# First expert layer of a two-layer model: the first bias leaves two TensorE products for a ScalarE read-out

## The diff under test

The bias is loaded once and turned by TensorE to one column of 128 for each expert and block of 128 channels (`b1T`). The products with `sel` are gone and the first weight product of each block starts the sum. ScalarE now reads each block of 128x256 by itself, with relu and its bias column, to fp32 in on-chip memory (`f1`, two buffers), and then forms `hh` from `f1` in one instruction of 1024 elements. VectorE forms `hl` from `f1` and `hh`. TensorE's hidden(i+2) now waits for the four read-outs of tile i only, and its first instruction waits for the late loads.

```diff
-        b1f, b1s = sb("b1f", [64, P]), sb("b1s", [P, P], F16)
-        sel = sb("sel", [P, E * FC], F16)
+        b1f, b1T = sb("b1f", [E * FC, P]), sb("b1T", [P, E * FC])
+        f1 = [sb(f"f1{k}", [P, FC, TS]) for k in range(2)]
...
-                A(b1s[0:64], b1f[:], ACT.Copy, scale=W1S).then_inc(s_hi, 1)
+                act.wait_ge(s_bt, 1)
+                A(b1T[:], bank[3][:, 0:E * FC], ACT.Copy, scale=XW).then_inc(s_hi, 1)
...
-                for i in range(NTS):
+                def biased(i):
+                    e = act.value_load(expert[chunk_of[i]][0:1, i - base[chunk_of[i]]:i - base[chunk_of[i]] + 1], min_val=0, max_val=E - 1)
                     act.wait_ge(s_h, i + 1)
+                    if i >= 2:
+                        act.wait_ge(s_hl, i - 1)
+                    for c in range(FC):
+                        at0 = 1024 + 1024 * (i % 2) + c * TS
+                        ins = A(f1[i % 2][:, c], psum[:, at0:at0 + TS], ACT.Relu, bias=b1T[:, bass.ds(e * FC + c, 1)])
+                    ins.then_inc(s_f, 1)
+
+                def high_hidden(i):
+                    act.wait_ge(s_f, i + 1)
                     if i >= 3:
                         act.wait_ge(s_y, i - 2)
-                    A(hh[i % 3][:].rearrange("p c n -> p (c n)"), psum[:, 1024 + 1024 * (i % 2):2048 + 1024 * (i % 2)],
-                      ACT.Relu).then_inc(s_hh, 1)
+                    A(hh[i % 3][:].rearrange("p c n -> p (c n)"), f1[i % 2][:].rearrange("p c n -> p (c n)"), ACT.Copy
+                      ).then_inc(s_hh, 1)
+
+                for i in range(NTS):
+                    biased(i)
+                    high_hidden(i)
...
+                pe.wait_ge(s_p2, 16 * n_late)
+                pe.transpose(bank[3][:, 0:E * FC], b1f[:], ident[0:E * FC, 0:E * FC]).then_inc(s_bt, 1)
                 pe.wait_ge(s_lo, 1)
...
                     if i >= 2:
-                        pe.wait_ge(s_hl, i - 1)
+                        pe.wait_ge(s_f, i - 1)
...
-                        pe.matmul(psum[:, at0:at0 + 2 * TS].rearrange("p (c n) -> p c n", c=2), b1s[:],
-                                  sel[:, bass.ds(e * FC + c0, 2)].unsqueeze(2).broadcast_to([P, 2, TS]),
-                                  start=True, stop=False)
                         for c in (c0, c0 + 1):
...
-                            pe.matmul(o, w1h[:, bass.ds(e, 1), w], xh, start=False, stop=False)
+                            pe.matmul(o, w1h[:, bass.ds(e, 1), w], xh, start=True, stop=False)
...
-                    V.scalar_tensor_tensor(hl[i % 3][:].rearrange("p c n -> p (c n)"),
-                                           psum[:, 1024 + 1024 * (i % 2):2048 + 1024 * (i % 2)], 0.0,
-                                           hh[i % 3][:].rearrange("p c n -> p (c n)"), ALU.max, ALU.subtract
-                                           ).then_inc(s_hl, 1)
+                    V.tensor_tensor(hl[i % 3][:], f1[i % 2][:], hh[i % 3][:], ALU.subtract).then_inc(s_hl, 1)
```

More of the change, by code:

```diff
@@ L1088, in top2_experts @@
         rth, rtl = sb("rth", [P, E], F16), sb("rtl", [P, E], F16)
-        b1f, b1s = sb("b1f", [64, P]), sb("b1s", [P, P], F16)
-        sel = sb("sel", [P, E * FC], F16)
+        b1f, b1T = sb("b1f", [E * FC, P]), sb("b1T", [P, E * FC])
+        f1 = [sb(f"f1{k}", [P, FC, TS]) for k in range(2)]
+        s_f, s_bt = g["semaphores"](ctx, "e_f", "e_bt")
         b2f = sb("b2f", [33, E, D])
@@ L1138, in top2_experts @@
         s_out = g["semaphores"](ctx, *[f"e_out{k}" for k in range(NO)])
-        n_late, n_consts = 6, 11 + 2 * len(CT)
+        n_late, n_consts = 5, 9 + 2 * len(CT)
         groups = [(c, t) for c, (lo, hi) in enumerate(CHUNKS) for t in range(lo // GT, hi // GT)]
@@ L1154, in _ @@
                 weights.load(sp)
-                for r in (0, 32):
-                    sp.dma_start(b1f[r:r + 32], a["L0_ffn_b1"].rearrange("e (c q) -> (e c) q", q=P)).then_inc(s_p2, 16)
+                sp.dma_start(b1f[:], a["L0_ffn_b1"].rearrange("e (c q) -> (e c) q", q=P)).then_inc(s_p2, 16)
                 sp.wait_ge(s_c, 1)
@@ L1208, in _ @@
                 V.memset(b2p[:], 0.0).then_inc(s_c, 1)
-                V.memset(b1s[:], 0.0).then_inc(s_c, 1)
-                V.memset(sel[:], 0.0).then_inc(s_c, 1)
                 V.memset(hs_row[:], XW).then_inc(s_c, 1)
@@ L1216, in _ @@
                 V.memset(ones[:], 1.0).then_inc(s_c, 1)
-                n = 10
+                n = 8
                 for c in range(len(CT)):
@@ L1348, in _ @@
                 gates(1)
-                for i in range(NTS):
+                act.wait_ge(s_owner, len(CT))
+                def biased(i):
+                    e = act.value_load(expert[chunk_of[i]][0:1, i - base[chunk_of[i]]:i - base[chunk_of[i]] + 1], min_val=0, max_val=E - 1)
                     act.wait_ge(s_h, i + 1)
+                    if i >= 2:
[6 more added lines that the diff above has]
+                    act.wait_ge(s_f, i + 1)
                     if i >= 3:
                         act.wait_ge(s_y, i - 2)
-                    A(hh[i % 3][:].rearrange("p c n -> p (c n)"), psum[:, 1024 + 1024 * (i % 2):2048 + 1024 * (i % 2)],
-                      ACT.Relu).then_inc(s_hh, 1)
+                    A(hh[i % 3][:].rearrange("p c n -> p (c n)"), f1[i % 2][:].rearrange("p c n -> p (c n)"), ACT.Copy
[3 more added lines that the diff above has]
+                    high_hidden(i)
             @block.tensor
             def _(pe):
+                pe.wait_ge(s_p2, 16 * n_late)
+                pe.transpose(bank[3][:, 0:E * FC], b1f[:], ident[0:E * FC, 0:E * FC]).then_inc(s_bt, 1)
                 pe.wait_ge(s_lo, 1)
@@ L1414, in hidden @@
                         at0 = 1024 + 1024 * (i % 2) + c0 * TS
-                        pe.matmul(psum[:, at0:at0 + 2 * TS].rearrange("p (c n) -> p c n", c=2), b1s[:],
-                                  sel[:, bass.ds(e * FC + c0, 2)].unsqueeze(2).broadcast_to([P, 2, TS]),
-                                  start=True, stop=False)
                         for c in (c0, c0 + 1):
                             o, w = psum[:, at0 + (c - c0) * TS:at0 + (c - c0 + 1) * TS], slice(c * P, (c + 1) * P)
-                            pe.matmul(o, w1h[:, bass.ds(e, 1), w], xh, start=False, stop=False)
+                            pe.matmul(o, w1h[:, bass.ds(e, 1), w], xh, start=True, stop=False)
                             pe.matmul(o, w1h[:, bass.ds(e, 1), w], xl, start=False, stop=False)
-                            mm = pe.matmul(o, w1l[:, bass.ds(e, 1), w], xh, start=False, stop=c > c0)
+                            mm = pe.matmul(o, w1l[:, bass.ds(e, 1), w], xh, start=False, stop=True)
                     mm.then_inc(s_h, 1)
@@ L1441, in _ @@
                 pe.wait_ge(s_counted, len(CT))
-                pe.wait_ge(s_lo, 7)
+                pe.wait_ge(s_lo, 5)
                 owners = {}
@@ L1472, in low_biases @@
                     dve.wait_ge(s_hi, 3)
-                    V.scalar_tensor_tensor(b1s[32:64], b1f[32:64], W1S, b1s[32:64], ALU.mult, ALU.subtract).then_inc(s_lo, 1)
                     link(V.scalar_tensor_tensor(b2l[32:33], b2f[32:33], W2S, b2p[32:33], ALU.mult, ALU.subtract))
                     V.tensor_copy(b2p[32:33], b2l[32:33]).then_inc(s_lo, 1)
-                    for r in (0, 32):
-                        i = V.tensor_scalar(sel[r:r + 32], ident[r:r + 32, r:r + 32], XS0, None, ALU.mult)
-                    i.then_inc(s_lo, 1)
                 def image_statistics():
```

## What the kernel has to compute

```python
logits = xf @ router_w                      # D = 128, E = 8
gate_vals, idx = jax.lax.top_k(logits, 2)
gates = jax.nn.softmax(gate_vals, axis=-1)
for e in range(E):
    h = jax.nn.relu(xf @ w1[e] + b1[e]) @ w2[e] + b2[e]     # F = 512
    y = _layernorm(xf + h, gamma[e], beta[e])
    w = jnp.sum(jnp.where(idx == e, gates, 0.0), axis=-1)
    out = out + w[:, None] * y
```

## The kernel as it stood

| what | value |
|---|---|
| kernel before, median of three runs | 1156.45 us |
| the profiled execution | 1151.93 us, span 1150.0 us |
| mean granted TensorE clock over the span | 0.824 |
| PE, DVE, ACT, POOL busy, share of the span | 69%, 64%, 25%, 49% |
| tile stage: first and last ScalarE read-out of `e_hh` | 303.3 us and 543.6 us, 62 in all |
| 340 to 380 us: PE, DVE, POOL busy, granted clock | 31.07, 24.02, 31.08 us, 0.87; 8 tiles |
| 380 to 420 us: PE, DVE, POOL busy, granted clock | 32.25, 23.88, 23.07 us, 0.91; 8 tiles |
| 460 to 500 us: PE, DVE, POOL busy, granted clock | 40.00, 34.73, 11.66 us, 1.00; 12 tiles |
| DVE `e_hl` (L1607), 128x1024 | 62 of 1223 ns, idle before 43.5 us in all, ended by ACT |
| ACT `h` (L1316), 128x512 from on-chip memory to fp16 | 12 of 629 ns |
| 300 to 420 us: PE waiting for the transposed fetch `e_xE` | 18.6 us in 3 waits |

### Its profile

How to read it: one execution, slowest core, us unless ns; L and a number is a source line. 1 busy time by engine, 2 the same in 40 slices (tenths; PEclk the granted TensorE clock), 3 DMA queues, 4 the chain that set the end, 5 groups by cost and what they waited for, 6 DMA issues and landing times.

```text
span 1150.0 us, 21709 instructions
## 1 busy us (share of the span) xinstructions
PE 794.1 (69%) x6311; PEld 601.1 (52%) x6311; DVE 737.1 (64%) x2654; ACT 291.1 (25%) x507; POOL 564.7 (49%) x805
## 2 busy tenths in 40 slices
PE   1895701111686989999004899999999999987780
PEld 1884601111475768888002556566565566655570
DVE  3249547426665768888105788899988997754440
ACT  1342445434121213232001222222222222221120
POOL 3242553770487822232388655667665421115573
PEclk9997555555688989999557889999999998878795
DMA  8960060110177333332311011111111000026760
GB/s 210 328 177 1 1 203 4 35 51 13 30 211 201 91 75 80 80 78 68 101 35 36 24 26 35 45 39 41 44 39 39 26 22 24 26 50 128 195 150 10
DMA packets 146076, 88.37 MB, mean 77 GB/s; under 512 B 73657, under 2 KB 136981, under 8 KB 145471
## 3 DMA queue, kind: packets, MB, share of 16 engines
q1 hardware_dynamic: 122712, 57.95, 19.2%
q0 software_dynamic: 10752, 22.80, 6.6%
q10 hardware_dynamic: 12519, 6.45, 2.5%
HBM read 34.09 MB, written 38.64 MB: 63 GB/s over the span
## 4 chain that ended last, share of the span: by engine, by line
PE 21%; DVE 12%; issue 6%; POOL 5%; DMA 3%; SPq 2%; ACT 1%; ACTq 0%; DVEq 0%; POOLq 0%
PE psum L2118 5%; PE psum L2137 3%; POOL a_got L1886 3%; SPq L1830 2%; DMA a_xT<-a_row 2%; PE psum L2212 1%; PE psum L2223 1%; PE psum L2213 1%; DVE a_xf L2496 1%; DVE a_pz L2429 1%; DVE a_xn L2402 1%; PE psum L2167 1%; PE psum L2270 1%; DVE a_c L2460 1%; DVE a_wl L2466 1%
## 5 line engine op out<-in xcount | busy, mean ns | idle before, releaser
L1252 POOL DMA_INDIRECT rows_in<-h,e_place x96 | 96.1, 1001 | 72.6 <-DVE e_place L1569 45.3
L2118 PE MATMUL psum<-a_qkv,cst 96*96 96x512 f32 x224 | 113.3, 613 | 1.7 <-DVE a_qkv L2411 1.6
L1354 ACT ACTIVATE e_hh<-psum 128x1024 f16<-128x1024 f32 x62 | 63.5, 1024 | 191.3 <-PE psum L1422 188.9
L1910 POOL DMA_INDIRECT rows<-a_row,a_place x48 | 47.9, 998 | 128.1 <-DVE a_place L2533 112.3
L1886 POOL DMA_INDIRECT a_got<-rows_out,h_tok x96 | 95.5, 995 | 28.2 <-issue 16.1
L1607 DVE SCALAR_TENSOR_TENSOR e_hl<-psum,e_hh 128x1024 f16<-128x1024 f32 x62 | 75.8, 1223 | 43.5 <-ACT e_hh L1354 43.4
L1436 PE MATMUL psum<-m_w2h,e_hh 128*128 x496 | 91.9, 221 | 0.0
L1437 PE MATMUL psum<-m_w2l,e_hh 128*128 x496 | 91.8, 221 | 0.0
L1438 PE MATMUL psum<-m_w2h,e_hl 128*128 x496 | 91.7, 221 | 0.0
L2137 PE MATMUL psum<-a_wqkv,a_xnT 128*96 128x512 f32 x128 | 71.2, 684 | 18.2 <-POOL a_row L1951 11.9
L1919 POOL DMA_INDIRECT out_dram<-a_x_og,a_x_r x62 | 60.5, 975 | 39.1 <-DVE a_x_og L2600 22.9
(11 more groups left out here) (410 smaller groups left out, 2508.0 us busy)
## 6 DMA issues: line engine op xcount, KB each, us to landing
rows_in<-nothing SPq DMA_DIRECT2D x1, 7936.0 KB, 35.4
rows_out<-e_og SPq DMA_DIRECT2D x62, 128.0 KB
a_x_r<-rows ACTq DMA_DIRECT2D x31, 132.0 KB, 2.9
img<-in_x_dram SPq DMA_DIRECT2D x2, 1728.0 KB, 8.7
img<-in_x_dram SPq DMA_DIRECT2D x2, 1632.0 KB, 10.1
h_tok<-h_rows SPq DMA_DIRECT2D x1, 3168.0 KB, 15.7
h_rows<-h_tok SPq DMA_DIRECT2D x1, 2112.0 KB
h_tok<-in_txt_dram SPq DMA_DIRECT2D x1, 2048.0 KB, 16.3
```

Source lines behind the costliest of these rows:

```text
L1252: V.indirect_dma_start(rows_in, bass.IndirectOffsetOnAxis(ap=place[:, k, j:j + 1], axis=0), row16[:, j].rearrange("p h d -> p (h d)"), Non ...
L1354: A(hh[i % 3][:].rearrange("p c n -> p (c n)"), psum[:, 1024 + 1024 * (i % 2):2048 + 1024 * (i % 2)], ACT.Relu).then_inc(s_hh, 1)
L2118: pe.matmul(bank[b][0:L2, :], con(m), flat(x), start=True, stop=True).then_inc(s, 1)
```

## A guess before measuring

TensorE set the second half's pace at 3.42 us a tile; after the change the 4.2 us chain would bind, at 3.59 us. Some 36 tiles losing 0.17 us add 6 us, giving 1162.5 us, between 1153 and 1175 us.

## On the chip

Change in run time: +2.6%.

| | time, us |
|---|---|
| kernel before, median of four | 1154.99 (1152.12 to 1157.9) |
| changed kernel, median of four | 1184.44 (1180.59 to 1191.65) |
| ratio, 95% interval | 1.0262 (1.0205 to 1.0319) |

The changed kernel is slower by 29.5 us. Its profiled execution was the longest of the four (1191.65 us, span 1189.8 us), so the stage is read from the trace and the total from the medians.

A forecast was written before the change was run, and what follows sets the result against it.

The forecast's parts named there:

- The direction: Whole kernel: slower by over 0.5%, chance 0.55, against 0.35 for within 0.5% and 0.10 for faster.
- the first mechanism: Second half of the tile stage: ScalarE's added work makes the hidden-to-output chain about 4.2 us, so freed TensorE time becomes waiting.
- The prices of the pieces: Chain of a tile: 256-element read-out 0.38 us plus 0.09 for bias, four about 1.8, copy 1.05, VectorE's difference 1.22 us.
- The handovers of the chain: Between the engines' steps in a tile's chain: handovers add 0.15 us.
- the loss of a tile of the second half: Second half of the tile stage: two tiles take 4.2 + 2.98 us, 3.59 each; 0.17 us lost on some 36, 6 us.
- TensorE's share of two tiles: Second half of the tile stage: hidden(i+2) ends 2.98 us after output(i) starts.
- the first 26 tiles: Early tile stage: about 5 us each, GpSimd's sends and the fetches behind them in front, so they should hardly change.
- The feared fall of TensorE's clock: Second-half tiles: pauses lower the clock to 0.9, tiles take about 3.75 us, kernel some 12 us more; no chance given.
- the earlier release of the PSUM banks: Rival, second half: this and overlapping read-outs unbind the chain, 3.1 us a tile, 1145 us; faster by over 0.5%: 0.10.

## Afterwards

### Why the prediction missed

The change was forecast to cost 6 us (1162.5, at most 1175); it cost 29.5 us and took 1184.44 us. The direction and the first mechanism were right, one term was mis-sized, and one mechanism was missing. Two causes made the kernel slower: ScalarE's longer work for a tile, which costs 15.3 us more than the removed TensorE products give back (20.0 us by the end of the stage in the traces), and VectorE's second on-chip input, which holds up GpSimd's sends and costs 10.7 us by the traces and 15.3 us by the medians.

**Main cause: ScalarE's longer work lengthens the chain of a tile beyond the time that TensorE can fill.** The forecast was that the chain from the end of a tile's hidden products to the start of its output grows to about 4.2 us and that TensorE, which takes hidden products and outputs strictly in turn, then waits. The trace shows 4.11 us, and TensorE waits at every second output, by 0.71 us at one of them. VectorE's difference is what ends that wait. With VectorE reading PSUM as before and no bias products on TensorE, the kernel took 1169.17 us with the four biased read-outs and the copy, and 1134.67 us with the single read-out (without the bias): 34.5 us. A tile of the second half took 3.82 us in the one and 3.08 us in the other. These 34.5 us are more than the 19.2 us that leaving the two TensorE products out gives back (1153.88 to 1134.67 us), so the exchange alone loses 15.3 us.

**The prices of the pieces held.** A read-out of 256 elements with a bias column was forecast at 0.38 + 0.09 = 0.47 us and is 474 ns; the copy, forecast at 1.05 us, is 1057 ns; VectorE's difference stayed at 1223 ns. Four read-outs take 1.57 us rather than 1.8, as each overlaps the next by about 0.11 us ((4 x 0.474 - 1.57) / 3). The handovers of the chain come to 0.26 us (4.11 - 1.57 - 1.06 - 1.22) where 0.15 were forecast. That the chain as a whole came out so near, 4.11 against 4.2 us, is in part luck, since these two misses offset each other. The Trainium skill, ScalarE: Activation LUTs, section What ACT_TABLE_LOAD costs, states that each bias column given by its address adds about 93 ns and that back-to-back activations overlap by about as much; the first agrees with 581 against 491 ns for 128x384, the second with the 0.11 us here.

**The term that was mis-sized is the loss of a tile of the second half:** 0.17 us were forecast for each of 36 tiles, together 6 us; it is 0.36 us over 38 steps (3.81 against 3.45 us), 13.8 us. The forecast put TensorE's share of two tiles at 2.98 us. Two things were left out. Behind a wait the output's products, whose weights are addressed through a register, come more slowly: the first 15 take 1.15 us instead of 0.85. With the address fixed (every tile then uses expert 0) the first 15 took 0.85 us and a tile 3.65 us, which accounts for 0.17 us of each; the kernel took 1175.36 us. And the hidden products are over only when the last has drained, 0.27 us after its start and not 0.11. In the fixed-address kernel two tiles took 7.26 us for the most part (steps of 4.26 and 3.00): 4.1 us of chain, which leaves 3.15 us from the start of an output to the end of the next hidden products, where the forecast had 2.98.

**The step that failed outright was that the first 26 tiles "should hardly change", as GpSimd's sends were in front there.** They were in front, and the change made them slower. The first chunk, which has 23 tiles, took 123.7 us from its first `hh` (ScalarE's fp16 high part) to that of the second chunk, against 109.2 us. VectorE's new difference reads two operands from on-chip memory, and a send that GpSimd starts meanwhile ends about 0.84 us after it: 18 sends took up to 1.89 us in place of 0.97, 13.9 us in all over 0.97 each. With the low part taken from PSUM again and all else as changed, no send of the stage was long, the first chunk took 113.2 us, and the kernel took 1169.17 us in place of 1184.44: 15.3 us. So 10.5 of the 14.5 us by which the first chunk grew come from the sends, and the other 4.0 from the longer chain, which the forecast had put at nothing there. With that second on-chip operand put alone into the kernel before, the first chunk took 120.3 us and the kernel 1163.95 against 1153.88 us: 10.1 us. The Trainium skill, SBUF — State Buffer, section Who interferes with whom, states that a VectorE instruction with two SBUF inputs (SBUF is the on-chip memory) contends with a GpSimd instruction that reads SBUF. A send takes its destinations from a table in that memory, so by that rule the sends could suffer, and the traces agree: a send that started at 342.57 inside a difference that ended at 343.52 ended at 344.36. The diff shows the cause, as it replaces a PSUM operand with an on-chip one while GpSimd has some 60 sends to make beside the tiles. The trace of the kernel before shows its price: ahead of the tile stage a send that started inside a VectorE instruction of 0.69 us with two on-chip inputs took 1.20 us and ended 0.85 us after it.

**The sum of the causes**, by kernels that differ in one step each: -19.2 (products left out) + 34.5 (chain) + 15.3 (sends) = +30.6 us from 1153.88 to 1184.44 us. This sum of medians closes by construction, because the steps follow one another; the first comparison of the changed kernel with the one before gave 29.5 us. The start of the last `hh` of the stage, read from one trace of each kernel, moves by -16.8, +36.8 and +10.7 us in the same steps, +30.7 us in all. The 20.0 us that the first two leave are 14.0 us in the second chunk, 4.0 in the first and 2.0 ahead of the first `hh`. So the stage holds the whole loss, and the split between chain and sends is sure only to some 5 us.

**The feared fall of TensorE's clock did not come.** The granted clock in the window from 460 to 500 us is 1.00 before and after, although TensorE now waits at every second output. And the earlier release of the PSUM banks brings nothing: the hidden products that reuse them stand in TensorE's order behind an output that already waits for VectorE. With the release late again, and VectorE reading PSUM, the second chunk took 145.1 against 144.9 us.

### What to carry to other kernels

When work moves from the busy engine to an idle one, price the chain it lands in and set it against how far ahead the busy engine's order lets it run: here a tile's chain of about 2.3 us (1.02 and 1.22 us and the handover) fitted, one of 4.1 us did not, although ScalarE had time to spare. Look also at where operands lie: an operand moved from PSUM to on-chip memory left VectorE's time unchanged here (1223 ns) and held up GpSimd's sends, and that matters where GpSimd's sends feed the next stage. The kernel with ScalarE's bias and VectorE reading PSUM saves half of the loss and still trails the kernel before by 1.5%; it leaves the bias out of the low part, so it is a measurement and no replacement.

### What the hardware showed that was not expected

- A send of GpSimd (indirect DMA, 0.97 us alone) that starts inside a VectorE instruction of 1.22 us with two on-chip inputs ends 0.83 to 0.91 us after that instruction, wherever in it the send started (but for two that started in its last 0.02 us and took their usual time): 388.85 to 390.35 behind one that ended at 389.50, 342.57 to 344.36 behind one that ended at 343.52. VectorE's instruction itself stays at 1.22 us.
- The first 15 products of an output, 13 of them with a register in the address, take 0.84 us in the kernel before, where TensorE has no wait, and 1.14 to 1.27 us in the changed kernel, with steps of 0.11 us among those of 0.06. With fixed addresses they take 0.85 us right behind a wait of 1.11 us. Without the bias products, where TensorE does not wait but has less to do between outputs, they take 0.83 to 0.99 us.
